# Attention: the products with V in two 64-row halves, and a pair's sums gathered right behind their copy

**Profiler page.** The page is one execution under the profiler, slowest core; times in us unless marked ns, Lnnn a source line. Parts: engine busy times, 40 slices in busy tenths (PEclk is TensorE's granted clock), DMA queues, the critical chain, the costliest instruction groups (busy, mean ns, idle before and its releaser), DMA issues. The chain is left out here.

```text
span 1556.5 us, 26222 instructions; the slowest of 8 cores (1530.4 to 1556.5 us)
## 1 busy us (share of the span) xinstructions
PE 1317.4 (85%) x8361; PEld 656.4 (42%) x8361; DVE 653.1 (42%) x1380; ACT 844.6 (54%) x1155; POOL 252.0 (16%) x291
## 2 busy tenths in 40 slices
PE   4999657787789887899997845999899989999994
PEld 2555212222223322223232224766666565757571
DVE  4555465456446554443444361232323333232423
ACT  0222456677778787889887622223434444453512
POOL 2110010000300003000003202131414132323301
PEclk9999777899899998999998976999999999999997
DMA  8799100001100001000001196999897978879601
GB/s 128 131 199 175 52 1 1 21 21 29 67 22 21 21 21 56 21 1 21 21 21 55 26 165 165 182 192 165 163 171 138 176 148 174 172 157 156 146 24 54
DMA packets 46282, 143.23 MB, mean 92 GB/s; under 512 B 9267, under 2 KB 9811, under 8 KB 44992
## 3 DMA queue, kind: packets, MB, share of 16 engines
q0 software_dynamic: 31440, 109.88, 38.1%
q1 hardware_dynamic: 14704, 31.61, 7.7%
HBM read 193.67 MB, written 46.93 MB: 155 GB/s over the span
## 5 line engine op out<-in xcount | busy, mean ns | idle before, releaser
L671 ACT ACTIVATE PT<-pS 128x1024 bf16<-128x1024 f32 x544 | 522.1, 1045 | 109.2 <-PE pS L549 94.1
L564 PE MATMUL pAV<-PT,big 128*128 128x512 bf16 (+3 forms) x1280 | 355.1, 375 | 35.5 <-DVEq L754 27.2
L549 PE MATMUL pS<-LQZ,JLKT 64*128 64x512 bf16 (+3 forms) x1280 | 225.3, 371 | 55.0 <-ACT PT L671 45.0
L1312 PE MATMUL rpU<-xsT,big 128*128 128x288 bf16 x1408 | 205.7, 290 | 13.4 <-DVEq L1458 13.4
L1306 PE MATMUL rpG<-xsT,big 128*128 128x288 bf16 x1408 | 205.7, 290 | 9.2 <-ACTq L1375 8.1
L1457 DVE TENSOR_TENSOR rht<-rsg,rpU 128x288 bf16<-128x288 bf16 x176 | 79.9, 454 | 266.3 <-PE rpU L1312 226.1
L1374 ACT ACTIVATE rsg<-rpG 128x288 bf16<-128x288 f32 x176 | 72.4, 411 | 197.6 <-PE rpG L1306 180.0
L549 PEld LDWEIGHTS pS<-LQZ,JLKT 64*128 64x128 bf16 x1280 | 61.7, 94 | 277.7 <-issue 275.2
L564 PEld LDWEIGHTS pAV<-PT,big 128*128 128x128 bf16 x1280 | 86.0, 100 | 182.4 <-issue 176.0
L1312 PEld LDWEIGHTS rpU<-xsT,big 128*128 128x128 bf16 x1408 | 138.8, 99 | 53.5 <-issue 17.0
L1330 PE MATMUL rpD<-big,rht 128*128 128x512 bf16 x704 | 153.2, 379 | 6.8 <-ACTq L1345 5.9
(11 more groups left out here) (210 smaller groups left out, 1242.2 us busy)
## 6 DMA issues: line engine op xcount, KB each, us to landing
big<-w_gate_up POOLq DMA_DIRECT2D x88, 512.0 KB, 26.8
big<-w_down POOLq DMA_DIRECT2D x8, 2816.0 KB, 22.9
x_slots<-zrow SPq DMA_DIRECT2D x36, 258.0 KB, 17.6
xt<-x_t POOLq DMA_DIRECT2D x16, 514.0 KB, 13.8
res<-xq SPq DMA_DIRECT2D x15, 512.0 KB, 4.0
xs<-x_slots SPq DMA_DIRECT2D x7, 1032.0 KB, 18.1
x_rows<-acc SPq DMA_DIRECT2D x16, 256.0 KB, 4.3
wv<-W_v POOLq DMA_DIRECT2D x4, 512.0 KB, 14.6
```

The source lines that it names most:

```text
L549: ins = te.matmul(pS[n % 2][:, i, at:at + 512 - off], JLKT[half, kc * 128:(kc + 1) * 128], LQZ[half, p % 2, off:512], start=True, stop=Tru ...
L564: ins = te.matmul(pAV[:, i, off:512], Vb[:, kc, p, 64 * i:64 * i + 128], PT[n % RING][:, i, at:at + 512 - off], start=(kc == 0), stop=(kc ...
L671: s.activation(PT[n % RING][:], pS[n % 2][:], AF.Exp, bias=0.0, scale=SCALE).then_inc(expd, 1)
L1312: ins = te.matmul(pU[n % 2][:, 0:HALF], wgu[:, hc, 1, dc, :], xsT[e % 2][:, dc, c0:c0 + HALF], start=(dc == 0), stop=(dc == 7))
```

**Timings so far.**

| Stretch of the span, us | TensorE busy, us | ScalarE busy, us | VectorE busy, us | granted TensorE clock |
|---|---|---|---|---|
| 100 to 160 (projections) | 60.00 | 18.08 | 31.68 | 1.00 |
| 160 to 260 | 62.66 | 52.93 | 58.74 | 0.73 |
| 260 to 360 | 79.65 | 73.90 | 52.08 | 0.91 |
| 460 to 560 | 93.66 | 85.44 | 51.52 | 0.98 |
| 660 to 760 | 95.28 | 88.70 | 44.87 | 0.95 |
| 760 to 860 | 87.71 | 82.12 | 44.32 | 0.93 |

**Task.**

```python
L_q = exterior(q1, q2)                       # (B, T, 16, 6), unit length
JL_k = exterior(k1, k2) @ _J6.T
attn = jnp.einsum('bqhc,bkhc->bhqk', L_q, JL_k) * scale
attn = jnp.where(causal, attn, -jnp.inf)
attn = jax.nn.softmax(attn, axis=-1)
v = (x @ W_v + b_v).reshape(B, T, H, d_head)
out = jnp.einsum('bhqk,bkhd->bqhd', attn, v).reshape(B, T, D)
...
x = _layernorm(x + out @ W_o + b_o)
x = _layernorm(x + moe(x))                   # 8 experts, the best 2 per token
```

**Patch.** A step's product is split by keys: the two 64-row halves of the array each take 64 of the 128 keys, of different heads, and the other half of the keys follows one step later with the heads exchanged. Behind the scores of step n stand the second half of one product and the first half of the next. A pair's last half is therefore issued one step later than its last product was. The copy of a pair moves one step back with it, from two to three steps behind; the gather of the sums stays three steps behind but now stands right after the copy and before the mask; inversion and scaling move from four and six steps to five and seven. The work on the group before moves by one step as well. At the head of each step's products TensorE waits for its own product of the step before.

```diff
+    def meets(m):
+        return m + 3 + (place_of(m)[2] == 0)
+
+    HALVES = [sorted((m, n - meets(m)) for m in range(max(0, n - 6), min(n, STEPS)) if meets(m) in (n - 1, n))
+              for n in range(STEPS + 4)]
+    ORDER = {half: i + 1 for i, half in enumerate(sum(HALVES, []))}
+
+    def halves_through(m, second=1):
+        return ORDER[m, second]
...
-            def attend(g, p, s):
-                n = step(g, p, s)
-                if s >= 8 * g:
-                    te.wait_ge(masked, diag(g, p, s) + 1)
-                else:
-                    te.wait_ge(expd, n + 1)
-                for i in range(2):
-                    if s == 0 and n:
-                        te.wait_ge(av_out, 2 * (8 * g + p) - 1 + i)
-                    for kc, off, at in parts(g, s):
-                        ins = te.matmul(pAV[:, i, off:512], Vb[:, kc, p, 64 * i:64 * i + 128],
-                                        PT[n % RING][:, i, at:at + 512 - off],
-                                        start=(kc == 0), stop=(kc == 8 * g + 5))
+            def half_product(m, second, alone):
+                g, p, s = place_of(m)
+                c = (meets(m) + second) % 2
+                if not second:
+                    if s >= 8 * g:
+                        te.wait_ge(masked, diag(g, p, s) + 1)
+                    else:
+                        te.wait_ge(expd, m + 1)
+                if alone and halves_through(m, second) > 1:
+                    te.wait_ge(av, halves_through(m, second) - 1)
+                for kc, off, at in parts(g, s):
+                    for h in range(2):
+                        i = (c + h) % 2
+                        half = slice(64 * h, 64 * h + 64)
+                        if kc == 0 and not second and m:
+                            te.wait_ge(av_out, 2 * (8 * g + p) - 1 + i)
+                        ins = te.matmul(pAV[:, i, off:512], Vb[half, kc, p, 64 * i:64 * i + 128],
+                                        PT[m % RING][half, i, at:at + 512 - off],
+                                        start=(kc == 0 and not second), stop=(kc == 8 * g + 5 and bool(second)),
+                                        tile_position=(64 * h, 0))
                 ins.then_inc(av, 1)
...
+            def products(n):
+                for k, (m, second) in enumerate(HALVES[n]):
+                    half_product(m, second, k == 0)
...
                         scores(g, p, s)
-                        for m in due(n):
-                            attend(*place_of(m))
+                        products(n)
...
                 if n >= RING:
-                    s.wait_ge(av, n - RING + 1)
+                    s.wait_ge(av, halves_through(n - RING))
...
-                P = behind(n, 4)
+                P = behind(n, 5)
                 if P is not None and by_scalar(P):
                     invert(P)
...
-                if behind(n, 6) is not None:
-                    scale_heads(behind(n, 6))
-                if behind(n, 2) is not None:
-                    take_av(behind(n, 2))
+                if behind(n, 7) is not None:
+                    scale_heads(behind(n, 7))
+                if behind(n, 3) is not None:
+                    take_av(behind(n, 3))
+                    gather_sums(behind(n, 3))
                 if s >= 8 * g:
                     mask(g, p, s)
-                if behind(n, 3) is not None:
-                    gather_sums(behind(n, 3))
```

More of the change, by code:

```diff
@@ L488, in worked @@
         for qq in range(4):
-            if g and n == step(g, 0, 0) + 7 + qq * EVERY[g] + WORK[g][name]:
+            if g and n == step(g, 0, 0) + 8 + qq * EVERY[g] + WORK[g][name]:
                 return qq
@@ L494, in routing @@
         g = place_of(n)[0]
-        return g and n == step(g, 0, 0) + 7 + 3 * EVERY[g] + WORK[g]["logits"] + d
+        return g and n == step(g, 0, 0) + 8 + 3 * EVERY[g] + WORK[g]["logits"] + d
     with nc.Block() as blk:
@@ L552, in scores @@
                 ins.then_inc(score, 1)
-            def attend(g, p, s):
-                n = step(g, p, s)
-                if s >= 8 * g:
-                    te.wait_ge(masked, diag(g, p, s) + 1)
-                else:
-                    te.wait_ge(expd, n + 1)
-                for i in range(2):
-                    if s == 0 and n:
-                        te.wait_ge(av_out, 2 * (8 * g + p) - 1 + i)
-                    for kc, off, at in parts(g, s):
-                        ins = te.matmul(pAV[:, i, off:512], Vb[:, kc, p, 64 * i:64 * i + 128],
-                                        PT[n % RING][:, i, at:at + 512 - off],
-                                        start=(kc == 0), stop=(kc == 8 * g + 5))
+            def half_product(m, second, alone):
[18 more added lines that the diff above has]
+                                        tile_position=(64 * h, 0))
                 ins.then_inc(av, 1)
-            def due(n):
-                return [m for m in (n - 4, n - 3) if m >= 0 and (place_of(m)[2] == 0) == (m == n - 4)]
+            def products(n):
+                for k, (m, second) in enumerate(HALVES[n]):
+                    half_product(m, second, k == 0)
             def project(g, qq, c0, c1):
@@ L636, in _ @@
                         if g:
-                            o = (n - step(g, 0, 0) - 7) % EVERY[g]
-                            qq = (n - step(g, 0, 0) - 7) // EVERY[g]
+                            o = (n - step(g, 0, 0) - 8) % EVERY[g]
+                            qq = (n - step(g, 0, 0) - 8) // EVERY[g]
                             if 0 <= qq < 4 and o < 8:
@@ L648, in _ @@
                                 router(g - 1, worked(n, "router"))
-                            if routing(n, 5):
+                            if routing(n, 6):
                                 count(g - 1)
-            for m in range(STEPS - 3, STEPS):
-                attend(*place_of(m))
+            for n in range(STEPS, len(HALVES)):
+                products(n)
             for qq in range(3):
@@ L750, in take_av @@
             def take_av(P):
-                v.wait_ge(av, after(P))
+                v.wait_ge(av, halves_through(after(P) - 1))
                 for i in range(2):
@@ L937, in _ @@
                     choose(g - 1)
-                if routing(n, 6):
+                if routing(n, 7):
                     place(g - 1)
```

**Estimate beforehand.** It took ScalarE to pace the attention's plain steps. From sums (-20 us), fewer gaps and row changes (-6) and a longer wait for the copy (+11) it got -15 us: 1539 us, with 1510 to 1568 us 8 times in 10.

**After the run.** New time over old: 1.0056, so slower.

The changed kernel is slower by about half a per cent: 1565.16 us against 1557.84 us before (medians of 20 executions of each), ratio 1.0056, 95% interval 1.0029 to 1.0084. Timed again beside the last experiment it gave 1.0087, 1.0047 to 1.0127. The profiled execution took 1562.89 us; its slowest core, core 5, has a span of 1561.1 us.

The account below looks back on a forecast made before the run.

Parts of the forecast that it names:

- -20 - 6 + 11 = -15 us: Whole kernel: 20 us less waiting for sums, 6 us from fewer TensorE gaps, 11 us more waiting for the copy.
- The change of rows is not on the path: Attention's plain steps: ScalarE sets the pace, so dropping the 64/128-row change shortens a pass already ending 0.05 us early.
- The sums: End of a pair: gathering directly behind the copy removes about 20 of ScalarE's 29.2 us of waiting.
- The longer wait for the copy: Between pairs: last product a step later, next first product unmoved; some 14 us over 31 pairs, about 3 paid before.
- The further 6 us: TensorE in the attention: fewer idle gaps and products without a change of rows may give 6 us.
- A lower clock: Attention: 100 more steps at 1.47 instead of 0.91 us add 56 us, about 1595 us; slower by over 2%: 0.10.

Follow-up runs that it names:

- the last experiment: The changed kernel with only the first half of a pair's second product held back one more step; ratio 1.0042 to the kernel before.

**Why the prediction was wrong.**

It forecast 1539 us, about 15 us faster; the change is slower, 1565.16 us against 1557.84 us, ratio 1.0056. That is inside its range of 1510 to 1568 us, but the other way. The main cause is that the split puts a pair's last half product one step later while the next pair's first product stays where it was, so that one score pass instead of two runs while VectorE copies the finished pair. TensorE's wait for the copy rose from 28.3 to 51.8 us and ScalarE's wait for scores from 90.4 to 125.2 us, while its wait for the sums fell by 29.7 us. The attention, from the first copy of a pair to the last, took 684.3 us instead of 676.8 us. (Lengths and waits are means over four cores, those of the die whose attention is the shorter in the profile.)

Two runs show the cause. With the first halves of a pair's first two products one step later, so that two score passes stand behind the copy again, the wait for the copy was 22.2 us and the attention 663.1 us; the ratio was 0.9985, so no loss was measured any more. That this kernel is faster than before is not shown by the times (interval 0.9940 to 1.0030). With whole-row products in the steps of the change the wait for the copy was 49.8 us: it comes from the later step and not from the halves.

The step of the prediction that failed is the sum -20 - 6 + 11 = -15 us: it added the wait for the sums and the wait for the copy as separate terms. Measured one at a time, the sums were worth about 5 us and not 20, and taking back the later step, put at a net 11 us, gave 21 us.

**The change of rows is not on the path: right.** The prediction said that ScalarE paces the plain steps and that a shorter TensorE pass buys nothing there. The products follow their scores after 0.22 us instead of 0.33 us, and score passes still start 0.91 to 0.92 us apart. The Trainium skill, "TensorEngine Tiling (Array Packing)", Key Properties, says that a change of the tiling mode drains TensorE; the trace agrees, with about 0.11 us from scores to products. In the steps with a projection, which uses all rows, both changes stay, as forecast: 1.29 us from scores to scores (692.14 to 693.43 us of the span after) as before (1.29 us).

**The sums: the row was read as a gain, and it was mostly a wait moved.** The prediction expected 20 of ScalarE's 29.2 us of waiting for the sums to go. The wait went down by 30 us. But moving the gather alone took only 12 us from it and 5 us from the attention (671.6 us, ratio 0.9957). And the changed kernel with the gather in its old place had nearly no wait for the sums either (5.2 us), and ratio 1.0060. Sums and next scores hang on the same copy: once ScalarE has to wait for the scores behind the copy, the sums are ready when it comes to them. When the step was given back and the wait for scores fell by 37 us, 19.5 us of the wait for the sums returned.

**The longer wait for the copy: right mechanism, too small.** The prediction put it at 14 us, of which 3 us was paid before. ScalarE's wait for scores grew by 35 us, but 30 us of that stands in place of the wait for the sums; as a cost, giving the step back is the measure, 21 us of attention. Counted from the kernel with the gather moved alone, the split cost 12.7 us (671.6 to 684.3 us), near the 11 us; so the larger miss is the gain set against it. Two things were left out.

- In the first group a pair has only 5 steps, and it gains most from earlier sums. Over its eight pairs the copies span 71.5 us before, 63.5 us with the gather moved alone and 74.2 us in the change. With whole rows in the change's steps they span 71.7 us, and with the step given back 64.6 us. So the later product used up the sums' gain there.
- A pair's first two products are issued in one step, before and after, and in the change most of this work stands behind the copy: three of the four matmuls of these half products wait for the second copy, and the step behind has three half products instead of two. At one pair's end, three quarters through the pairs, with the granted clock at 1.00, three steps from the first score pass behind the start of the copy took 3.88 us before, 4.74 us with whole rows in the change's steps, where the two products go out in two steps, and 5.17 us in the change. There the later step costs 0.86 us and the rest 0.43 us.

Over the whole attention the whole rows were 8.4 us shorter than the change, in the first, third and fourth group. Holding back only the second product's first half made the change 3.1 to 3.9 us shorter, but not at the pair's end just named. How much of the 8.4 us is this bunching, how much the halves themselves and how much their wait for TensorE's own product of the step before stays open. The ratios of the two kernels with whole rows and with halves (1.0026 and 1.0056) have overlapping intervals, so this share rests on the traces.

The further 6 us, put down to fewer gaps and to products without a change of rows, were measured by no run alone. They may lie in the 8.5 us by which the attention is shorter with the step given back than with the gather moved alone (663.1 against 671.6 us), but the times do not show them (0.9985 against 0.9957).

**A lower clock, named as the way to a slower kernel, was not it.** The mean granted clock of the cores is 0.926 to 0.935 after and 0.925 to 0.934 before. From 415 to 620 us it is a little lower on the cores compared, 0.93 to 0.94 against 0.94 to 0.97. It is worth little: in the second profile of the change one core had 0.96 in this stretch, and its attention was 682.7 us against 683.0 to 684.5 us of the three others of its die, which had 0.93.

**What to carry to other kernels.**

When a producer and a consumer share one buffer without a second copy, count what runs between the last write and the next first write: splitting work over steps moves the last write later, and the gap must be given back on the other side. Two waits of one engine that hang on the same work of another are not two gains; take one away and look at which of the two rows grows before adding the gain to a sum. And a shorter pass on an engine that nobody waits for bought nothing here (the step stayed at 0.91 us), while the work that stood behind a wait was paid in the steps that followed.

**What the runs showed of the hardware.**

Matmuls of 64 rows on the two halves of the array, four in a step that write two accumulators in turn, take as long as two of 128 rows. In the kernel after, 0.43 us pass from the first half to the next scores, which use 64 rows too (702.50 to 702.93 us, core 5), and 0.53 us to a projection, which uses 128. In the kernel before, the whole-row pair takes 0.45 us to the projection and 0.54 us to the scores (693.81 to 694.35 us, core 3). So a change of rows costs about 0.1 us either way, and the one that was taken away behind the scores comes back ahead of the projection.

One die's cores show gaps that end with nothing of their own core (the trace calls the releaser "remote"): 9 to 21 us over the attention on cores 4 to 7 of the change, none on cores 0 to 3, and up to 9.0 us on the slower die of the kernel before. On core 5 TensorE's four end at 426, 612, 847 and 852 us; GpSimd's scattered stores of rows run from 414 to 424, 601 to 611 and 840 to 850 us. What releases them was not tried.
